# A two-layer graph kernel: matrix cells laid out in the order of their loads, and a slot plan that prefers neighbours

## The edit

The DRAM tensor of the cells becomes flat: the loads' data stand one behind the other in the order of issue, and within a load the cells of each partition stand side by side. A load into neighbouring slots is one run per partition on both sides. In the plan, an arrangement of several cells with a stride over 1 costs 0.5 for each cell, on top of its wait. The number of cells of a load is still the first, counted down from all, whose cost is zero, and that cost now has the addition in it; if none has zero cost, the largest number is taken. The clock advances by the wait alone, as before.

```diff
--- before.py
+++ after.py
@@ -17,6 +17,7 @@
 import concourse.bass as bass
 from concourse import mybir
 from contextlib import ExitStack
+from itertools import accumulate
 
 CORES = 8
 P = 128
@@ -68,6 +69,7 @@
 CELL_TIME, PRODUCT_TIME, SUM_TIME, DEGREE_TIME, SCALE_TIME = 0.73, 2.0, 0.7, 2.0, 5.0
 DMA_START, PE_START, TOKENS_END = 8.0, 35.0, 30.0
 APART = 20
+SPREAD, AT_ONCE = 0.5, 0.0
 
 
 class Load:
@@ -219,7 +221,8 @@
                 wait = max(free - clock["dma"], 0)
                 spare = sum(free_until(x) - e for x, e in zip(slots, ends))
                 spare += APART * sum(apart((r, g), x) for (r, g), x, h in zip(cells, slots, held) if h)
-                cost = (wait, spare, max((holder[x] if holder[x] is not None else -1) for x in slots), stride, a)
+                apart_cost = SPREAD * len(cells) if stride > 1 and len(cells) > 1 else 0
+                cost = (wait + apart_cost, wait, spare, max((holder[x] if holder[x] is not None else -1) for x in slots), stride, a)
                 if best is None or cost < best[0]:
                     best = (cost, slots)
             if len(cells) == 1:
@@ -233,7 +236,7 @@
             options = {m: x for m, x in options.items() if x}
             if not options:
                 raise ValueError(f"no slot for {load.kind} {cells[0]}")
-            count = next((m for m, x in options.items() if x[0][0] == 0), max(options))
+            count = next((m for m, x in options.items() if x[0][0] <= AT_ONCE), max(options))
             cost, slots = options[count]
             part = Load(load.kind, cells[:count])
             part.slots = slots
@@ -241,7 +244,7 @@
             part.over = max((holder[x] for x in slots if holder[x] is not None), default=-1)
             part.over_tokens = any(holder[x] is None and x >= XT0 for x in slots)
             loads.append(part)
-            clock["dma"] += cost[0] + CELL_TIME * count
+            clock["dma"] += cost[1] + CELL_TIME * count
             if load.kind != "again":
                 clock["dve"] = max(clock["dve"], clock["dma"]) + SUM_TIME * count
             sum_end.append(clock["dve"])
@@ -260,7 +263,6 @@
     nc = bass.Bass("TRN2", target_bir_lowering=False)
 
 
-    adj_d = nc.dram_tensor("adj_cells", [STEPS, PAIRS, P, CELL], f32, kind="ExternalInput").ap()
     own_d = nc.dram_tensor("adj_own", [PIECES, P, PIECE_K * OWN], f32, kind="ExternalInput").ap()
     xt_d = nc.dram_tensor("x_turned", [SLABS, P, SLAB], f32, kind="ExternalInput").ap()
     x_d = nc.dram_tensor("x_tiles", [SLABS, P, SLAB_T * D], f32, kind="ExternalInput").ap()
@@ -269,6 +271,8 @@
     out_d = nc.dram_tensor("out_turned", [D, OWN], f32, kind="ExternalOutput").ap()
 
     loads, work, slot_of, free_after, last_load = place()
+    firsts = list(accumulate([len(x.cells) for x in loads], initial=0))
+    adj_d = nc.dram_tensor("adj_cells", [firsts[-1] * P * CELL], f32, kind="ExternalInput").ap()
     summable = [x for x in loads if x.kind in ("row", "column")]
     again = [x for x in loads if x.kind == "again"]
     number = {x: n for n, x in enumerate(summable)}
@@ -386,16 +390,18 @@
         def _(sp):
             for j in range(SLABS):
                 sp.dma_start(xt[j], xt_d[j]).then_inc(xt_in[j], 16)
-            for load in loads:
+            for turn, load in enumerate(loads):
                 if load.over >= 0:
                     sp.wait_ge(summed, sums_through(load.over))
                 if load.after:
                     sp.wait_ge(multiplied, load.after)
                 if load.over_tokens:
                     sp.wait_ge(centred, SLABS)
-                r, g = load.cells[0]
-                count = len(load.cells)
-                src = adj_d[r, g:g + count] if load.kind == "row" else adj_d[r:r + count, g]
+                src = adj_d[firsts[turn] * P * CELL:firsts[turn + 1] * P * CELL].rearrange("(p c e) -> p c e", p=P, e=CELL)
+                dst = cells_of(load).rearrange("p c a w -> p c (a w)")
+                if len(load.slots) > 1 and load.slots[1] - load.slots[0] == 1:
+                    src = src.rearrange("p c e -> p (c e)")
+                    dst = flat[:, load.slots[0] * CELL:(load.slots[-1] + 1) * CELL]
                 if load.kind == "again":
                     signal = again_in[again.index(load)]
                 else:
@@ -403,7 +409,7 @@
                     signal = loaded[n % LOAD_SEMS]
                     if n >= LOAD_SEMS:
                         sp.wait_ge(summed, n - LOAD_SEMS + 1)
-                sp.dma_start(cells_of(load).rearrange("p c a w -> p c (a w)"), src.rearrange("c p e -> p c e")).then_inc(signal, 16)
+                sp.dma_start(dst, src).then_inc(signal, 16)
             for j in range(XB, SLABS):
                 sp.wait_ge(slab_done, j - XB + 1)
                 sp.dma_start(xb[j % XB], x_d[j].rearrange("p (t f) -> p t f", f=D)).then_inc(xb_in[j % XB], 16)
@@ -931,16 +937,17 @@
         return np.concatenate([tail, head], axis=axis)
 
     nc = graph_layers()
+    loads = place()[0]
     x, adj = np.asarray(x), np.asarray(adj)
     maps = []
     for c in range(CORES):
         first = (c + 1) * OWN % N
         a = rolled(rolled(adj, first, 0), first, 1)
         xs = rolled(x, first, 0)
-        cells = a[:N - OWN].reshape(STEPS, W, PAIRS, STEP_T, P).transpose(0, 2, 4, 3, 1)
+        cells = a[:N - OWN].reshape(STEPS, W, PAIRS, STEP_T, P).transpose(0, 2, 4, 3, 1).reshape(STEPS, PAIRS, P, CELL)
         own = a[N - OWN:].reshape(OWN, PIECES, PIECE_K, P).transpose(1, 3, 2, 0)
         maps.append({
-            "adj_cells": np.ascontiguousarray(cells).reshape(STEPS, PAIRS, P, CELL),
+            "adj_cells": np.concatenate([np.stack([cells[cell] for cell in x.cells], axis=1).reshape(-1) for x in loads]),
             "adj_own": np.ascontiguousarray(own).reshape(PIECES, P, PIECE_K * OWN),
             "x_turned": np.ascontiguousarray(xs.reshape(SLABS, SLAB, D).transpose(0, 2, 1)),
             "x_tiles": np.ascontiguousarray(xs.reshape(SLABS, SLAB_T, P, D).transpose(0, 2, 1, 3)).reshape(SLABS, P, SLAB_T * D),
```

## The computation

```python
def _L0_gnn_ref(input, adj, weight, bias):
    a = adj + jnp.eye(n)
    d = jax.lax.rsqrt(jnp.sum(a, axis=1))
    return (d[:, None] * a * d[None, :]) @ (input @ weight) + bias

def _L1_gnn_ref(z, dist_matrix, W, B):
    msg = z @ W + B
    sens = exp(-(1/dist_matrix - 1)**2 / (2 * 0.5**2))
    return jnp.where(dist_matrix < 1.0, sens, 0.0) @ msg

h = jnp.maximum(_layernorm(x), 0.0)
x = x + _L0_gnn_ref(h, adj, L0_weight, L0_bias)      # x: 4096 x 128, adj: 4096 x 4096, float32
h = jnp.maximum(_layernorm(x), 0.0)
x = x + _L1_gnn_ref(h, adj, L1_W, L1_B)
```

## The kernel as it stood

| | before |
|---|---|
| median of 3 runs | 402.65 us (401.39 to 402.96) |
| the profiled execution | 401.57 us, span 400.0 us |
| TensorE busy | 338.8 us (85%) |
| VectorE busy | 241.2 us (60%) |
| ScalarE busy | 157.2 us (39%) |
| DMA packets | 40377, 83.92 MB |
| matmuls of cell pairs, 512 columns | 272, 645 ns each |
| matmuls of single cells, 256 columns | 352, 390 ns each |
| loads of 4, 3, 2 and 1 cells | 31, 16, 35 and 27 |

### Its profile

The page is one execution under the profiler, slowest core; times in us unless marked ns, Lnnn a source line. Parts: engine busy times, 40 slices in busy tenths (PEclk is TensorE's granted clock), DMA queues, the critical chain, the costliest instruction groups (busy, mean ns, idle before and its releaser), DMA issues.

```text
span 400.0 us, 4656 instructions; the slowest of 8 cores (390.8 to 400.0 us)
## 1 busy us (share of the span) xinstructions
PE 338.8 (85%) x1172; PEld 204.9 (51%) x1172; DVE 241.2 (60%) x361; ACT 157.2 (39%) x359; POOL 16.3 (4%) x20
## 2 busy tenths in 40 slices
PE   4992692886978799997999789979989968999996
PEld 2881340442446377663644537746544546656552
DVE  0379538768586879787766369858443854512330
ACT  3243030020312303330302806999799899512200
POOL 1000000000000000000000000000130530100000
PEclk9997597796989899999999969989998995999999
DMA  7999999999999999999284999199750210000000
GB/s 198 301 320 283 280 323 278 331 295 306 280 313 273 332 295 322 293 322 325 92 224 128 305 321 329 48 308 327 251 224 0 54 52 2 28 0 2 0 1 26
DMA packets 40377, 83.92 MB, mean 210 GB/s; under 512 B 2208, under 2 KB 2720, under 8 KB 39328
## 3 DMA queue, kind: packets, MB, share of 16 engines
q1 hardware_dynamic: 38192, 74.19, 59.7%
q10 hardware_dynamic: 2160, 9.44, 7.6%
HBM read 83.36 MB, written 0.26 MB: 209 GB/s over the span
## 4 chain that ended last, share of the span: by engine, by line
PE 31%; DMA 25%; SPq 21%; ACT 11%; issue 7%; DVE 4%; ACTq 1%; DVEq 0%
SPq L406 20%; DMA store<-adj_cells 17%; DMA store<-adj_own 8%; PE bank L558 7%; PE bank L503 7%; PE bank L484 6%; PE bank L489 3%; ACT store L635 2%; PE bank L549 2%; ACT store L632 2%; PE bank L535 2%; PE bank L541 2%; PE bank L529 1%; ACT dstep L609 1%; DVE col_sum L802 1%
## 5 line engine op out<-in xcount | busy, mean ns | idle before, releaser
L484 PE MATMUL bank<-store,support 128*128 128x512 f32 x272 | 136.3, 645 | 28.5 <-DMA store<-adj_cells 25.6
L484 PEld LDWEIGHTS bank<-store,support 128*128 128x128 f32 x272 | 54.8, 207 | 87.9 <-issue 86.8
L489 PE MATMUL bank<-store,support 128*128 128x256 f32 x352 | 85.4, 390 | 5.2 <-ACT support L621 5.2
L489 PEld LDWEIGHTS bank<-store,support 128*128 128x128 f32 x352 | 68.0, 196 | 25.6 <-issue 17.7
L758 DVE TENSOR_TENSOR row_part<-row_part,store 128x1024 f32<-128x1024 f32 x42 | 51.5, 1225 | 21.8 <-DMA store<-adj_cells 19.1
L595 ACT ACTIVATE degree<-bank 128x2 f32<-128x2 f32 (+1 forms) x15 | 2.5, 168 | 156.1 <-PE bank L466 156.1
L503 PE MATMUL bank<-store,support 128*128 128x512 f32 x64 | 35.0, 700 | 10.0 <-DMA store<-adj_own 7.5
L834 DVE TENSOR_TENSOR own_sum<-own_sum,store 128x512 f32<-128x512 f32 x30 | 21.8, 726 | 14.7 <-DMA store<-adj_own 12.2
L503 PEld LDWEIGHTS bank<-store,support 128*128 128x128 f32 x64 | 13.8, 225 | 29.7 <-issue 29.6
L558 PE MATMUL bank<-store 128*128 128x512 f32 x64 | 28.5, 592 | 0.0
L714 POOL TENSOR_TENSOR store<-store,bias 128x512 f32<-128x512 f32 x8 | 15.0, 1881 | 328.9 <-DMA store<-x_tiles 328.9
(11 more groups left out here) (75 smaller groups left out, 297.3 us busy)
## 6 DMA issues: line engine op xcount, KB each, us to landing
store<-adj_cells SPq DMA_DIRECT2D x31, 1024.0 KB, 18.2
store<-adj_cells SPq DMA_DIRECT2D x35, 512.0 KB, 13.6
store<-adj_cells SPq DMA_DIRECT2D x16, 768.0 KB, 15.7
store<-adj_own ACTq DMA_DIRECT2D x8, 1024.0 KB, 8.9
store<-adj_cells SPq DMA_DIRECT2D x27, 256.0 KB, 13.6
store<-x_turned SPq DMA_DIRECT2D x8, 256.0 KB, 6.2
store<-x_tiles SPq DMA_DIRECT2D x5, 256.0 KB, 2.6
store<-x_tiles ACTq DMA_DIRECT2D x3, 256.0 KB, 8.6
```

The source lines that it names most:

```text
L484: last = pe.matmul(bank[j][:, :].rearrange("p (h w) -> p h w", w=W), support[:, k, :], cut, start=first, stop=False, skip_group_check=True)
L489: last = pe.matmul(bank[j][:, half], support[:, k, :], store[:, slot, a, :], start=first and n == 0, stop=False, skip_group_check=True)
```

## On the chip

The kernel now needs 2.9% less time.

The changed kernel takes 390.83 us (median of 4 runs, 389.57 to 392.13) against 402.80 us (401.39 to 403.06) of the kernel before on the same chip: a ratio of 0.971, with a 95% interval of 0.967 to 0.975. The kernel became 12 us faster. The span of the slowest core fell from 400.0 to 389.4 us.

The account below looks back on a forecast made before the run. The prediction took the supply of matrix cells by saturated DMA engines to bound the kernel up to about 150 us. 402.65 us less 9 for a higher rate plus 1.5 for split loads gave 395.0 us, between 384 and 406.

Parts of the forecast that it names:

- The bound: Up to about 150 us the supply of matrix cells bounds the kernel: DMA engines 99 to 100% busy, TensorE idle 34.0 us.
- the mean of 303 GB/s: DMA rate up to 150 us; slices at 331 and 332 GB/s were taken to show the engines can move more.
- The other support: Three slices from 220 to 250 us, with the large pieces of the own rows, show 305 to 329 GB/s.
- The mechanism: Loads of cells become one run of memory, pieces grow from 2 KB to 4, 6 or 8 KB, giving a higher rate.
- the estimate of 325 GB/s: Rate expected for the cell loads up to 150 us after the change, against a mean of 303 GB/s.
- The term of the rate: In the stretch from 15 to 150 us, 40.9 MB at 325 GB/s take 126 us, 9 us less.
- The sum: 402.65 us, less 9 us for the higher rate, plus 1.5 us for split loads, is about 395 us.
- The cost of the plan: Splitting loads gives more issues and smaller additions, about 1.5 us taken back.
- The feared plan with longer waits for slots: Slower side: single loads waiting for slots or unreachable pairs add about 9 us of cell waits, 411 us; slower had chance 0.25.
- busy for 94% of the time from 150 us on: TensorE's share of busy time after 150 us, so nothing more is gained there.

## Review

### Why the prediction was right, and where it missed

The prediction was 395.0 us, between 384 and 406, with 0.62 for faster; measured were 390.83 us, 12.0 us less than before.

**The main cause of the outcome** is the layout, which lets the saturated DMA engines move the same bytes at a higher rate, about half of it because a column's load no longer steps by 4 MB and half because the pieces are longer. With the layout changed and the plan of slots as before, the kernel took 392.8 us where the kernel before took 407.5 on the same chip (ratio 0.963) and two repeats of the whole change took 392.1 and 393.4 us. With the plan changed and the layout as before it took 407.0 us (0.999). Between 15 and 150 us the rate went from 302 GB/s before to 333 after. The gain differed by chip: two runs of the whole change had ratios of 0.961 and 0.963 on the chip where the kernel before took 407.5 us, and the change had 0.971 where that took 402.8 us.

**The bound was read rightly.** Before, the DMA engines are 99 to 100% busy up to 150 us while TensorE idles for 34.0 of the 135 us from 15 us on. After, they are as busy, and TensorE idles for 24.8 us (135 - 110.2). That the mean of 303 GB/s was not a limit was read from slices of 331 and 332 GB/s in the trace of before, and the rate after is indeed 333. But the swing was not looked into. The slow slices are those in which column loads moved (270, 280 and 283 GB/s in three such stretches), the fast ones those of row loads (323 and 322 GB/s between them), all with pieces of 2 KB. The other support, three slices of 305 to 329 GB/s with the large pieces of the own rows, was weak: from 220 to 250 us the queue with the own rows moved 2.87 MB and that of the cells 6.65 MB. By the Trainium skill's page "HBM Reference" (Specifications (TRN2)), a core has about 358 GB/s with both cores of a pair at work; the trace after stays below that, at 348 GB/s in its best slice up to 150 us.

**The mechanism was half of it.** The prediction gave the higher rate to longer pieces alone. With the whole change but 256 unused bytes between the pieces, so that they stay at 2 KB, the rate was 313 GB/s and the time 396.3 us against 402.0 before: longer pieces are worth the step from there to about 333 GB/s and some 1.5% of the time (0.984 against 0.969 on the same chip, where pieces as long as with the change, laid out by partition, took 389.1 us). The other half is a distance of 4 MB. In the old tensor the cells of a column lie 16 cells of 256 KB apart, so a load of a column reads each partition's pieces at steps of 4 MB. The old layout with one unused cell behind every row, and hence 4.25 MB, took 395.3 us against 402.5 (0.982) at 317 GB/s, with pieces of 2 KB and 38,464 packets; the same loads at 4 MB ran at 297 GB/s, with a ratio of 0.999. Two stretches of column loads ran at 310 and 320 GB/s with 4.25 MB and at 258 and 272 with 4 MB. The prediction did not see this, though the diff shows the column's slice and its stride. So it is in part luck that the time came out near: the estimate of 325 GB/s was meant for longer pieces and drew on slices that were fast because no column was in them. The Trainium skill's page "DMA: Bandwidth & Descriptors" (Latency and other measured facts, the row on the HBM row pitch) says that copies between HBM tensors lose rate when the distance from one partition to the next is a large power of two, 4 MiB among them, and that a pad of 4 KiB restores it. Here the distance is from one piece to the next within a partition and the pad was 256 KB; the runs agree in direction, with 297 to 317 GB/s.

**The term of the rate was too small.** The sum put an estimated 325 GB/s in the stretch up to 150 us, 9 us less. At the measured 333 GB/s the same 40.9 MB take 122.8 us, 12.2 us less, and the first product with the own rows did start 14.2 us earlier (188.4 to 174.2 us). Where the other 2 us come from is open; the mean of a matmul of 512 columns fell from 645 to 621 ns and TensorE's granted clock rose from 0.85 to 0.91 in the stretch, and no run takes this apart.

**The cost of the plan was put at 1.5 us; the runs can't show it or rule it out.** The loads rose from 109 to 126, those of single cells from 27 to 52, and the plan alone left the time at 0.999 (0.992 to 1.006), an interval of some 3 us to either side. The feared plan with longer waits for slots, at 411 us, did not come: TensorE's wait for cells at the wide matmul fell from 25.6 to 12.9 us with the whole change, and was 22.9 us with the plan alone.

**Of the lead, 3.5 us were given back after the first own product**, which the sum put at nothing. It took TensorE as busy for 94% of the time from 150 us on, but that row ends at 200 us; up to the end it is 228.0 of 250 us, 91%. The lead of 14.2 us at the first own product is 13.3 at the second, 11.2 at the third and 10.7 us at the first product of the second layer. In this stretch the loads of the own rows, which ScalarE issues in its turn after a step's scales, stand on the chain with 11 to 12 us each, and TensorE's wait for them rose from 7.5 to 10.5 us in all, 1.6 us of it behind the first own product. That these waits are a part of what was given back is read from the two traces and was not tried by an earlier issue; the rest is open. The deviations of the sum partly cancel: against it the rate gave 3 us more and 2 us came from an open source, the 1.5 us for the plan don't show, and 3.5 us were given back. That leads to the 10.6 us between the two profiled executions; the medians lie 12.0 us apart.

### What to carry to other kernels

Where a trace shows saturated DMA engines at a rate that swings from slice to slice, look at the addresses before the schedule: let what one partition receives in a load be one run on both sides, and see that no load steps by 4 MB (steps of 256 KB cost nothing here; other powers of two were not tried). The second costs one unused cell behind each row of cells, 3.5 MB in all, and no new plan, and was worth 1.8% here. Where the fast and the slow slices differ in the kind of load that moves, as rows and columns did here, the trace of before names the slow kind already. And test a layout and a plan apart: this change came with both, and the layout alone had the gain.

### What the runs showed of the hardware

- Pieces of 2 KB in steps of 4 MB within the column loads held the whole stream at 297 GB/s; in steps of 4.25 MB it ran at 317, in steps of 256 KB at 315, and in steps of 2,304 bytes at 313. The column loads alone ran at 258 and 272 GB/s with 4 MB and at 310 and 320 with 4.25 MB, in two stretches each. Pieces of 2 to 8 KB ran at 333, and at 332 where the next partition's piece was 538 KB away. By which mechanism 4 MB hurts was not tried.
- A packet of the cells' queue took 103 ns of an engine on average with the plan alone (61.2% of 16 times 405.4 us over 38,464 packets, at 1,929 B) and 171 ns after (57.8% of 16 times 389.4 us over 21,056, at 3,524 B): 1.8 times the bytes in 1.7 times the time. Without the steps of 4 MB a packet of 1,929 B took 99 ns (60.1% of 16 times 394.8 us over 38,464, with the gaps of 256 bytes).
- Neighbouring pieces were joined into one packet without being told so: with the joining branch taken out, the queue still had 21,056 packets.
